# A factorization-machine recommender: eight more filler matmuls at the start, and the first-order sum on GpSimd

### What is the reference?

```python
X = X_sparse + offsets                                   # 1024 x 26 rows of the tables
fm1 = jnp.sum(fm1_emb[X], axis=1) + bias
fm1 = fm1 + X_dense @ fm1_dense_W.T + fm1_dense_b
E = emb_tables[:, X, :]
A = jnp.transpose(E, (1, 0, 2, 3))                       # 1024 x 26 x 26 x 16
P = A * jnp.swapaxes(A, 1, 2)
mask = jnp.triu(jnp.ones((F, F), jnp.float32), 1)
fm2 = jnp.einsum('bijd,ij->b', P, mask)[:, None]
dnn = A.reshape(A.shape[0], DNN_IN)                      # DNN_IN = 10816
dnn = dnn + jax.nn.relu(X_dense @ dense_W.T + dense_b)
h = jax.nn.relu(_bn(dnn @ W1.T + b1, g1, beta1))         # 256 wide, statistics over the batch
h = jax.nn.relu(_bn(h @ W2.T + b2, g2, beta2))           # 128 wide
out = h @ Wout.T + bout
return jax.nn.sigmoid(fm1 + fm2 + out)
```

### Which lines change?

Two filler matmuls of 256 columns are added between the first three turns and the first dense products, four between these and `turn(3)`, two between `turn(3)` and `turn(4)`. `fm1` becomes one running sum of 8 columns, which GpSimd adds to in place of its copy of each field's column; the reduction of `fm2` moves into VectorE's loop, behind the last product; GpSimd adds both and the two biases, and VectorE's four operations between the statistics of `acc[1][0]` and `acc[1][1]` are gone.

```diff
--- before.py
+++ after.py
@@ -198,7 +198,7 @@
         with nc.sbuf_tensor("tails", [P, NBT, NTAIL, TAILW], f32) as tails:
             pass
         tailsr = sb("tailsr", [P, NBT, NTAIL, TAILW], f32r)
-        fm1 = sb("fm1", [P, F, NBT], f32)
+        fm1 = sb("fm1", [P, NBT], f32)
         idx = sb("idx", [P, F, NBT], i32)
         par = sb("par", [P, NPAR], f32)
         w2 = sb("w2", [P, NHT, H2], f32)
@@ -287,6 +287,7 @@
         h1_done = [sem(f"h1_done{t}") for t in range(NHT)]
         h1_dve = sem("h1_dve")
         h2_dve, h2_act = sem("h2_dve"), sem("h2_act")
+        fm2_done = sem("fm2_done")
         aggr_done, norm_done, sum_done, y_done, y_out = (
             sem(n) for n in ("aggr_done", "norm_done", "sum_done", "y_done", "y_out"))
         block = ctx.enter_context(nc.Block())
@@ -392,7 +393,12 @@
                     if old < KEPT_DVE:
 
                         pool.wait_ge(kept2_done, kept2_count(old))
-                    nc.gpsimd.tensor_copy(fm1[:, old, :], gath[:, old % NA, :, ROW]).then_inc(fm1_done, 1)
+                    first_order = gath[:, old % NA, :, ROW]
+                    if old:
+                        pool.wait_ge(fm1_done, old)
+                        nc.gpsimd.tensor_tensor(fm1[:], fm1[:], first_order, ALU.add).then_inc(fm1_done, 1)
+                    else:
+                        nc.gpsimd.tensor_copy(fm1[:], first_order).then_inc(fm1_done, 1)
                 if f < F:
                     if f >= NA:
 
@@ -401,6 +407,14 @@
                         nc.gpsimd.indirect_dma_start(
                             gath[:, f % NA, t, :], None, table,
                             bass.IndirectOffsetOnAxis(ap=idx[:, f, t:t + 1], axis=0)).then_inc(gathered[f % NA][t // HALF], 16)
+
+            pool.wait_ge(fm1_done, F)
+            pool.wait_ge(fm2_done, 1)
+            nc.gpsimd.tensor_tensor(fin[:, 2, :], fm1[:], fin[:, 1, :], ALU.add).then_inc(fm1_done, 1)
+            pool.wait_ge(fm1_done, F + 1)
+            pool.wait_ge(par_in, 16)
+            nc.gpsimd.tensor_scalar(fin[:, 3, :], fin[:, 2, :], par[:, C_BIAS:C_BIAS + 1],
+                                    par[:, C_BOUT:C_BOUT + 1], ALU.add, ALU.add).then_inc(sum_done, 1)
 
         @block.scalar
         def _(act):
@@ -697,6 +711,10 @@
                         multiply(f, t)
                         if (t + 1) % HALF == 0 and f < KEPT_DVE:
                             keep2(f, t // HALF)
+                    if v == NU - 1:
+
+                        dve.wait_ge(prod_done, product_count(F - 1, NBT - 1))
+                        nc.vector.tensor_reduce(fin[:, 1, :], fm2[:], AX.X, ALU.add).then_inc(fm2_done, 1)
 
             def normalise(t, bias, g, beta):
 
@@ -731,13 +749,6 @@
             dve.wait_ge(aggr_done, 1)
             normalise(0, C_B1, C_G1, C_BETA1)
             statistics(1, 0)
-            dve.wait_ge(fm1_done, F)
-            dve.wait_ge(prod_done, product_count(F - 1, NBT - 1))
-            nc.vector.tensor_reduce(fin[:, 0, :], fm1[:].rearrange("p f t -> p t f"), AX.X, ALU.add)
-            link(nc.vector.tensor_reduce(fin[:, 1, :], fm2[:], AX.X, ALU.add))
-            link(nc.vector.tensor_tensor(fin[:, 2, :], fin[:, 0, :], fin[:, 1, :], ALU.add))
-            nc.vector.tensor_scalar(fin[:, 3, :], fin[:, 2, :], par[:, C_BIAS:C_BIAS + 1],
-                                    par[:, C_BOUT:C_BOUT + 1], ALU.add, ALU.add).then_inc(sum_done, 1)
             link(statistics(1, 1))
             nc.vector.bn_aggr(mv[:, 1, :], stats[:, 1, 0:2, :]).then_inc(aggr_done, 1)
             dve.wait_ge(aggr_done, 2)
@@ -879,11 +890,14 @@
             pe.wait_ge(ident_ready, 3)
             for bank in range(3):
                 turn(bank)
+            stay_warm(2, xps[NPS - 1])
             for j in range(3):
                 for half in range(2):
                     dense_product(j, half)
-            for bank in (3, 4):
-                turn(bank)
+            stay_warm(4, xps[NPS - 1])
+            turn(3)
+            stay_warm(2, xps[NPS - 1])
+            turn(4)
             stay_warm(4, xps[NPS - 1])
             for j in range(3):
                 transposes(j)
```

### What does the profiler show before the change?

How to read it: one execution, slowest core, us unless ns; L and a number is a source line. 1 busy time by engine, 2 the same in 40 slices (tenths; PEclk the granted TensorE clock), 3 DMA queues, 4 the chain that set the end, 5 groups by cost and what they waited for, 6 DMA issues and landing times.

```text
span 349.7 us, 6985 instructions
## 1 busy us (share of the span) xinstructions
PE 341.9 (98%) x2152; PEld 282.0 (81%) x2152; DVE 235.1 (67%) x888; ACT 265.3 (76%) x528; POOL 210.8 (60%) x243
## 2 busy tenths in 40 slices
PE   6999999999999999999999999999999999999996
PEld 4788888888888887888888888878888888888775
DVE  4556566666655555665566776777878798778594
ACT  6687878987788788887788777777777777776734
POOL 6777777777777777757557677377776763000000
PEclk9999999999999999999999999999999999999999
DMA  5767777888767776666657568467676878100000
GB/s 154 196 198 221 203 226 215 221 267 287 232 194 230 219 206 194 185 203 189 193 138 205 173 181 247 117 199 218 191 192 173 216 180 142 36 2 2 0 2 0
DMA packets 22411, 59.84 MB, mean 171 GB/s; under 512 B 4936, under 2 KB 5320, under 8 KB 22376
## 3 DMA queue, kind: packets, MB, share of 16 engines
q0 software_dynamic: 13312, 44.42, 47.2%
q1 hardware_dynamic: 8920, 14.98, 13.5%
q10 hardware_dynamic: 144, 0.01, 0.0%
HBM read 58.69 MB, written 0.70 MB: 170 GB/s over the span
## 4 chain that ended last, share of the span: by engine, by line
PE 89%; DVE 4%; ACT 3%; issue 2%; DMA 1%; SPq 0%; DVEq 0%; ACTq 0%
PE acc L841 63%; PE xps L817 12%; PE xps L795 12%; PE acc L858 1%; ACT xps L491 1%; DVE stats L726 1%; ACT xhi L502 1%; DMA kept<-small 1%; PE acc L934 1%; DVE stats L753 0%; ACT whi L412 0%; DVE kept L582 0%; ACT kept L427 0%; PE xps L772 0%; PE xps L901 0%
## 5 line engine op out<-in xcount | busy, mean ns | idle before, releaser
L401 POOL DMA_INDIRECT gath<-table,idx x208 | 202.7, 975 | 67.6 <-issue 57.9
L670 DVE TENSOR_TENSOR xlo<-xps,xhi 128x512 fp32r<-128x512 f32 x167 | 115.3, 691 | 100.9 <-ACT xhi L502 99.0
L841 PE MATMUL acc<-xhi,whi 128*128 128x512 f32 x334 | 145.5, 436 | 0.5 <-DVE xlo L670 0.3
L491 ACT ACTIVATE xps<-xps 128x512 f32<-128x512 f32 x170 | 99.4, 586 | 57.5 <-PE xps L795 56.4
L841 PE MATMUL acc<-xhi,wlo 128*128 128x512 f32 x334 | 131.4, 393 | 0.0
L841 PE MATMUL acc<-xlo,whi 128*128 128x512 f32 x334 | 131.3, 393 | 0.0
L502 ACT CAST xhi<-xps 128x512 fp32r<-128x512 f32 x167 | 98.9, 593 | 12.9 <-PE xps L817 12.6
L817 PEld LDWEIGHTS xps<-identr,gathr 128*128 128x128 f32 x624 | 82.3, 142 | 22.6 <-ACT xps L491 3.1
L795 PE MATMUL xps<-xd,dense 126*128 126x256 bf16 x340 | 90.6, 287 | 0.2 <-DVE dense L588 0.2
L817 PE MATMUL xps<-identr,gathr 128*128 128x128 f32 x624 | 84.2, 248 | 0.5 <-ACT xps L491 0.2
L841 PEld LDWEIGHTS acc<-xhi,wlo 128*128 128x128 f32 x334 | 62.7, 188 | 14.4
(11 more groups left out here) (82 smaller groups left out, 123.8 us busy)
## 6 DMA issues: line engine op xcount, KB each, us to landing
wraw<-w1t SPq DMA_DIRECT2D x43, 256.0 KB, 3.6
gath<-table,idx POOLq DMA_INDIRECT x208, 3.8
dense<-parts SPq DMA_DIRECT2D x24, 84.0 KB
parts<-dense SPq DMA_DIRECT2D x3, 227.7 KB
dense<-d SPq DMA_DIRECT2D x1, 227.9 KB, 3.9
dense<-d SPq DMA_DIRECT2D x1, 227.5 KB, 3.4
kept<-small SPq DMA_DIRECT2D x1, 196.0 KB, 2.5
w<-w2t SPq DMA_DIRECT2D x1, 128.0 KB, 3.2
```

The costliest lines, as they stand in the source:

```text
L401: nc.gpsimd.indirect_dma_start(gath[:, f % NA, t, :], None, table, bass.IndirectOffsetOnAxis(ap=idx[:, f, t:t + 1], axis=0)).then_inc(gath ...
L491: nc.scalar.activation(xps[u % NPS][:], xps[u % NPS][:], ACT.Relu).then_inc(relu_done, 1)
L670: nc.vector.tensor_tensor(x_at(xlo, late_lo, u), xps[u % NPS][:], x_at(xhi, late_hi, u).bitcast(f32), ALU.subtract).then_inc(lo_done, 1)
L841: ins = nc.tensor.matmul(acc[t][g][:], weights, moving, start=(kt == 0 and term == 0), stop=(kt == NKT - 1 and term == 2))
```

### How fast was the old version?

| | |
|---|---|
| median of three executions | 351.47 us (350.88 to 351.8) |
| the profiled execution: its time, its span | 351.48 us, 349.7 us |
| TensorE matmul busy | 341.9 us (98%) |
| ScalarE, VectorE, GpSimd busy | 265.3, 235.1, 210.8 us |
| chain that ended last | PE 89%, DVE 4%, ACT 3%, issue 2%, DMA 1% |
| granted clock from 0 to 20 us | 1.00 in each stretch |

### What was expected?

The prediction took TensorE to bound the kernel almost throughout, with a chain through VectorE, ScalarE and TensorE at the end. It summed 351.47 - 0.8 (start) - 0.4 (end) = 350.3 us, range 349.4 to 351.8.

### Faster or slower?

About level: a run takes 0.21% less time than it did.

| | before | changed |
|---|---|---|
| median, 22 executions each | 351.54 us (350.74 to 352.15) | 350.56 us (349.84 to 351.61) |
| ratio, 95% interval | | 0.9979 (0.9972 to 0.9985), that is 0.74 us less (0.53 to 0.98) |
| the profiled execution: its time, its span | 351.48, 349.7 us | 350.66, 348.9 us |

The change makes the kernel a little faster. Five landmarks of the two traces say where. The high part of a unit is ScalarE's 512-column cast behind its transposes; there is one for each unit in both traces.

The account below looks back on a forecast made before the run.

Parts of the forecast that it names:

- The end, 0.4 us: After the last layer-1 matmul: without VectorE's four small operations the last accumulator's statistics start 0.45 us earlier; 0.4 us counted.
- GpSimd's additions and the reduction inside the loop: In the layer: the reduction falls where VectorE has idle time, and GpSimd's additions are far from the path; no cost counted.
- The clock, a rise at about 10 us: Start phase: with TensorE busy from 5.70 us on, its rate rises from 1.2 to 2.4 GHz at about 10 us, not 13.7.
- a start 0.8 us earlier: Start phase: turns, fillers and first transposes run largely at twice the rate; first unit's transposes at 11.9 us instead of 12.65.
- 0.7 us of the fillers: Start phase: of 1.7 us for eight added fillers at 1.2 GHz, about 0.7 falls into TensorE's idle gaps.
- without an earlier rise: Start phase, strongest counter-case: the clock rises no earlier, fillers delay the start 1.0 us against 0.4 saved at the end: 352.1 us.
- What moves its first layer-1 matmul moves the rest with it: Whole kernel: TensorE bounds it almost throughout, so a shift of the first layer-1 matmul, at 14.13 us, carries through.

### Why the prediction came out near, with one step wrong and one missing

The main cause of the measured gain, 0.74 us by the ratio (0.53 to 0.98), is what the moved sums did: with the sums moved alone the kernel was 0.88 us faster (0.53 to 1.20). The fillers alone gave 0.46 (0.14 to 0.74), and nothing that the times can tell on top of the sums. The moved sums act twice. Taking four small VectorE operations from between two statistics shortens the end by 0.40 us, and the smaller `fm1` moves the tensors behind it, which shortens the layer by 0.2 to 0.4 us in the traces.

**The end, 0.4 us: right.** The prediction said that the statistics of the last accumulator would start 0.45 us earlier once VectorE's four operations were gone, and that 0.4 would be left. From the last layer-1 matmul to the first logit matmul the trace before has 8.58 us and the changed one 8.18. Every kernel with the sums moved has 8.18 or 8.19, every other 8.58 or 8.59. The statistics themselves started 0.42 us earlier against the last matmul's end (0.03 us after it where it was 0.45), so the ten filler matmuls behind kept back 0.02. That GpSimd's additions and the reduction inside the loop cost nothing that shows was right too: the reduction ran at 325.00 us, GpSimd was done at 329.74, and the first logit matmul came at 344.78.

**The clock, a rise at about 10 us, and a start 0.8 us earlier: right for the pair of traces.** It rose at about 9.8 us, after TensorE had been busy from 5.65 us on, and the first layer-1 matmul came at 13.24 instead of 14.13. One term was mis-sized: the prediction let 0.7 us of the fillers fall into TensorE's pauses, by busy times, which run past the start of the next row. Counted by starts (12 turns at 0.11 from 5.70, six dense products at 0.21 from 7.39) the pauses before 7.39 and 9.34 are about 0.4 and 0.7. So the fourth turn came at 9.52 us and not at 9.9, and without an earlier rise the eight fillers would have cost about 0.6 us by this estimate, not 1.0. With the rise, the last dense products before layer 1 came 1.2 us earlier (12.26 against 13.45), but the first layer-1 matmul only 0.89, since TensorE then waited 0.58 us for VectorE's split of the first unit. But one profile before was a poor base for the size. Without the fillers the clock rose at 13.7 us in one execution and at 11.3 in another, the sums moved alone, with the same TensorE instructions. In the kernel before with only `fm1` placed last, TensorE was at 2.4 GHz already at 5.66 us and back at 1.2 GHz at 8.85, after a pause of 1.13 us:

```profile
5.66 0.87 PE L858 MATMUL acc<-identb,kept 128*126 128x128 bf16 x12 [1.02 <-DVE kept L582]
6.91 0.81 PE L795 MATMUL xps<-xd,dense 126*128 126x256 bf16 x6 [0.38 <-DVE dense L588]
8.85 1.97 PE L858 MATMUL acc<-identb,kept 128*126 128x128 bf16 x16 [1.13 <-DVE kept L582]
```

From the first turn to the first layer-1 matmul the five executions without fillers took 7.86 to 8.43 us, 8.21 in the mean, and the three with them 7.59 to 7.63. So in these traces the fillers give 0.6 us on average, and a start that hardly varies. The Trainium skill, TensorE: Matmul & The Clock Gate, section "What's actually happening", says that the moment of the rise shifts from run to run, as the hardware's watch on the engine's activity isn't tied to the start of a kernel; these traces agree: without the fillers the last rise before layer 1 came anywhere from 11.3 to 13.7 us.

**"What moves its first layer-1 matmul moves the rest with it": wrong, and the step that failed.** The prediction took TensorE as the bound almost throughout, and indeed the trace before has no wait of TensorE for a gather. But having no wait says nothing of the slack, and the slack at unit 6 was smaller than the lead. Unit 6 is the first unit that needs the twelfth gather, issued by GpSimd for 128 samples. In the trace before, the four gathers of that unit had all landed by 22.34 us, as their semaphore's events show, and TensorE began to load the weights for the unit's transposes at 22.97: 0.63 us to spare, where the start was to come 0.9 earlier. The gathers' series hangs on GpSimd's own pace of 1.25 us each and not on TensorE; the twelfth was issued at 18.10 us before and at 18.09 changed. In the changed kernel it also took longer and landed at 23.06, TensorE stood 0.64 us for it, and the lead of 0.90 us at unit 5 was 0.01 at unit 6. With that gather replaced by a plain DMA the lead of the start lasted (0.68 us at unit 0, 0.69 at unit 6), and the kernel took 350.20 us against 350.56, in five executions whose interval overlaps with the changed kernel's; the same replacement in the kernel before changed nothing (351.65 against 351.62). How much is lost differs with the landing: with the fillers alone the gather landed at 22.70, a lead of 0.36 us was left, and the kernel gained 0.46 us (0.14 to 0.74). Over the six traces that have this gather, the landing lies anywhere from 21.27 to 23.06 us, and the two latest are those with the added fillers. Had the gather landed as in the trace before, about 0.3 of the 0.90 us would have been lost (an estimate from 22.34 and 22.97), and not all. Whether the fillers themselves make the gather land later, or the two traces happened to, isn't shown.

**The missing step.** Between unit 12 and the last layer-1 matmul the changed kernel gained 0.41 us, which no term of the sum names. Since `fm1` shrinks from 832 to 32 bytes of each partition, every tensor allocated behind it lies 800 bytes lower. With the sums moved but `fm1` kept at its old 832 bytes the stretch took 301.99 us, as before (301.92). With the kernel before and `fm1` allocated last, which moves the same tensors by 832 bytes, it took 301.20, and the kernel was 0.84 us faster (0.46 to 1.23). So by the traces the places of the tensors behind `fm1` matter there and the operations don't; the measured times agree with that, although the intervals of the moved sums at the new and at the old places overlap (0.88 and 0.56 us less).

The forecast of 1.2 us less was 0.8 for the start and 0.4 for the end; the changed trace has 0.0, 0.4, and 0.4 that was not foreseen. The time fell into the range by luck, as one gain stood in for the other, and because the range of 349.4 to 351.8 us holds the old time too. The gain is 0.21%, in the band within 0.3% that had the smaller chance (0.38, against 0.54 for more).

What stays open: why the places matter. The gain is spread over the layer, at most about 0.03 us in one unit in the mean of three traces against three, and most of it falls in the second half (0.12 us by unit 108, 0.37 by unit 168; with `fm1` last 0.26 and 0.70), and the waits that the trace lists for TensorE there are no shorter in the faster kernel (0.35 and 0.5 us for VectorE and ScalarE with `fm1` last, 0.34 and 0.21 before). By the Trainium skill, SBUF — State Buffer, section "SBUF: two separate sides", TensorE waits for no other engine's or DMA's access to SBUF. These traces neither bear that out nor speak against it: they name nothing that would tell what else it is. Also open is whether the fillers bring anything on top of the sums: 0.74 us with both against 0.88 with the sums alone are equal within their intervals.

### What carries over to other kernels?

A trace without waits for a transfer doesn't say how much earlier the engine could come; before counting a gain at the start as a gain at the end, take each early transfer's landing, from more than one trace, and compare it with when the engine would now want it. Where a stream of gathers runs at its own pace, one of the first can bound the start (here in both traces with the fillers and all gathers), and a faster start may then come through only with a change to that stream (one gather fewer on GpSimd's queue here). And a change that resizes a buffer also moves every buffer allocated behind it; when gains of a few tenths of a microsecond are at stake, run the old layout with the new code, and the new layout with the old code.

### What did the runs show that I had not expected?

- Moving one allocation, with no instruction changed, made the kernel 0.84 us (0.24%) faster, 0.46 to 1.23.
- The start phase with the same TensorE instructions reached the first layer-1 matmul 7.86 to 8.43 us after its first turn, by when the clock rose; once it was at 2.4 GHz at 5.66 us and was back at 1.2 at 8.85.
- The last landing that unit 6 needs, of the gather issued at 17.90 to 18.51 us, came 3.26 to 4.96 us after the issue in six traces (4.24 before, 4.96 changed, 4.64 with the fillers alone), where the median of all gathers is 3.7 to 3.8 us.
